# Transpositions in three column tiles and merged waits in the recurrence of a four-layer convolution network

## The edit

The matmul that turns `gated`, the one that turns `update`, and each matmul of the candidate's inputs become three, of 32 weight columns each, at columns 0, 32 and 64. VectorE's two waits before `gated` (for `reset` and for the hidden part of the candidate) become one on a semaphore that both raise. Its waits for `kept` and `less` before the new state become one in the same way, and the wait for the saved state moves ahead of `kept`.

```diff
-                    pe.matmul(slots, gru_wx[:, c, 2 * C:3 * C], x_norm_t[:, :, bass.ds(token, stride)].rearrange("p b t -> p t b"),
-                              start=(c == 0), stop=False, skip_group_check=True)
+                    for quad in range(C // 32):
+                        rows_q = slice(quad * 32, (quad + 1) * 32)
+                        pe.matmul(slots[rows_q, :, :], gru_wx[:, c, 2 * C + quad * 32:2 * C + (quad + 1) * 32],
+                                  x_norm_t[:, :, bass.ds(token, stride)].rearrange("p b t -> p t b"),
+                                  start=(c == 0), stop=False, skip_group_check=True)
...
                 def step(s, turn, ahead):
                     odd, t = turn % 2, turn % stride
-                    at_least(pe, less_ready, s)
+                    at_least(pe, parts_ready, 2 * s)
                     hidden(less, 0, R_PS, False, True).then_inc(r_done, 1)
                     at_least(pe, ht_ready, s)
-                    hidden(h_t[:, odd, :, :], 2, N_PS, True, True).then_inc(n_done, 1)
+                    hidden(h_t[:, odd, :, :], 2, N_PS, True, True).then_inc(factors_ready, 1)
                     hidden(h_t[:, odd, :, :], 1, Z_PS, False, True).then_inc(z_done, 1)
...
                     pe.wait_ge(gated_ready, s + 1)
-                    pe.matmul(PRE[turn // stride][:, t, :, :], gated, pick[:, :], start=False, stop=True,
-                              skip_group_check=True).then_inc(pre_done, 1)
+                    for quad in range(C // 32):
+                        rows_q = slice(quad * 32, (quad + 1) * 32)
+                        op = pe.matmul(PRE[turn // stride][rows_q, t, :, :], gated[:, rows_q], pick[:, :], start=False, stop=True,
+                                       skip_group_check=True)
+                    op.then_inc(pre_done, 1)
                     pe.wait_ge(update_ready, s + 1)
-                    pe.matmul(ZT, update, pick[:, :], start=True, stop=True).then_inc(zt_done, 1)
+                    for quad in range(C // 32):
+                        rows_q = slice(quad * 32, (quad + 1) * 32)
+                        op = pe.matmul(ZT[rows_q, :, :], update[:, rows_q], pick[:, :], start=True, stop=True)
+                    op.then_inc(zt_done, 1)
                     if ahead(1):
                         pe.wait_ge(x_ready, s + 2)
                         prepare(1 - odd)
-                        pe.wait_ge(kept_ready, s + 1)
+                        pe.wait_ge(parts_ready, 2 * s + 1)
                         hidden(kept, 0, R_PS, False, False)
...
                     act.wait_ge(r_done, s + 1)
-                    act.activation(reset, R_PS, ACT.Sigmoid).then_inc(reset_ready, 1)
+                    act.activation(reset, R_PS, ACT.Sigmoid).then_inc(factors_ready, 1)
...
-                    dve.wait_ge(reset_ready, s + 1)
-                    dve.wait_ge(n_done, s + 1)
+                    dve.wait_ge(factors_ready, 2 * (s + 1))
                     dve.tensor_tensor(gated, reset, N_PS, ALU.mult).then_inc(gated_ready, 1)
+                    at_least(dve, saved, s - 1)
                     dve.wait_ge(zt_done, s + 1)
-                    dve.tensor_tensor(kept[0:C, :, :], ZT, h_t[0:C, odd, :, :], ALU.mult).then_inc(kept_ready, 1)
+                    dve.tensor_tensor(kept[0:C, :, :], ZT, h_t[0:C, odd, :, :], ALU.mult).then_inc(parts_ready, 1)
                     dve.wait_ge(cand_ready, s + 1)
-                    dve.scalar_tensor_tensor(less[0:C, :, :], ZT, -1.0, cand, ALU.add, ALU.mult).then_inc(less_ready, 1)
-                    at_least(dve, saved, s - 1)
-                    dve.wait_ge(kept_ready, s + 1)
-                    dve.wait_ge(less_ready, s + 1)
+                    dve.scalar_tensor_tensor(less[0:C, :, :], ZT, -1.0, cand, ALU.add, ALU.mult).then_inc(parts_ready, 1)
+                    dve.wait_ge(parts_ready, 2 * (s + 1))
                     dve.tensor_tensor(h_t[0:C, 1 - odd, :, :], kept[0:C, :, :], less[0:C, :, :], ALU.add).then_inc(ht_ready, 1)
```

More of the change, by code:

```diff
@@ L933, in build @@
         PRE = [bank[4 + q][0:C, :].rearrange("p (t c b) -> p t c b", t=stride, b=IMAGES) for q in range(2)]
[L934 to L940, removed]
+        banks_clear, x_ready, x_used, r_done, z_done = (
+            sem("gr_banks_clear"), sem("gr_x"), sem("gr_x_used"), sem("gr_r"), sem("gr_z"))
+        factors_ready, update_ready, gated_ready, pre_done, cand_ready = (
+            sem("gr_factors"), sem("gr_update"), sem("gr_gated"), sem("gr_pre"), sem("gr_cand"))
+        zt_done, parts_ready, ht_ready, saved = (
+            sem("gr_zt"), sem("gr_parts"), sem("gr_ht"), sem("gr_saved"))
         with nc.Block() as block:
```

## The computation

```python
def _gru_dir(x, wih, whh, bih, bhh, reverse):
    if reverse:
        x = jnp.flip(x, 1)
    gx = jnp.einsum('blc,gc->blg', x, wih) + bih
    ...
    def step(hprev, gxt):
        gh = hprev @ whh.T + bhh
        r = jax.nn.sigmoid(gxt[:, :h] + gh[:, :h])
        z = jax.nn.sigmoid(gxt[:, h:2 * h] + gh[:, h:2 * h])
        n = jnp.tanh(gxt[:, 2 * h:] + r * gh[:, 2 * h:])
        hn = (1.0 - z) * n + z * hprev
        return (hn, hn)
    _, ys = jax.lax.scan(step, h0, jnp.swapaxes(gx, 0, 1))
```

## Where the time went without the edit

| what | value |
|---|---|
| device time, median of 3 runs | 1206.39 us (1205.8 to 1206.42) |
| profiled execution, its time | 1204.83 us |
| profiled execution, its span | 1203.0 us |
| PE busy | 1068.8 us (89%), 18494 matmuls |
| DVE busy | 629.7 us (52%) |
| ACT busy | 485.3 us (40%) |
| starts of successive gated products (L1050) | 700.54, 702.76, 704.98, 707.14 us |
| idle time of DVE before the 256 gated products | 144.4 us |
| idle time of ACT before the 256 tanh (L1035) | 106.3 us |

### Its profile

The page is one execution under the profiler, slowest core; times in us unless marked ns, Lnnn a source line. Parts: engine busy times, 40 slices in busy tenths (PEclk is TensorE's granted clock), DMA queues, the critical chain, the costliest instruction groups (busy, mean ns, idle before and its releaser), DMA issues. The chain is left out here.

```text
span 1203.0 us, 43371 instructions
## 1 busy us (share of the span) xinstructions
PE 1068.8 (89%) x18494; PEld 790.9 (66%) x18494; DVE 629.7 (52%) x2108; ACT 485.3 (40%) x1423; POOL 408.5 (34%) x1192
## 2 busy tenths in 40 slices
PE   2999999888886978999999999999999999778898
PEld 1999866566664655666666666666666666754557
DVE  8444744599987354333333333333333333988651
ACT  0122554577774534333333333333333333435243
POOL 6000021588786221333233223322332232553420
PEclk8999999999998987999999999999999999989999
DMA  5500000000000000000000000000000000041101
GB/s 197 125 1 2 1 1 1 1 3 2 2 2 1 1 1 3 3 4 3 4 4 3 4 4 3 3 4 4 3 4 3 3 4 3 1 59 24 39 14 40
DMA packets 13470, 17.53 MB, mean 15 GB/s; under 512 B 8873, under 2 KB 11676, under 8 KB 12926
## 3 DMA queue, kind: packets, MB, share of 16 engines
q1 hardware_dynamic: 12522, 12.49, 4.4%
q10 hardware_dynamic: 756, 2.28, 0.5%
HBM read 11.42 MB, written 1.57 MB: 11 GB/s over the span
## 5 line engine op out<-in xcount | busy, mean ns | idle before, releaser
L957 POOL COPY arena<-work 96x32 f32<-96x32 f32 x256 | 53.3, 208 | 397.6 <-DVE work L1058 397.6
L1030 ACT ACTIVATE scratch<-bank 128x96 f32<-128x96 f32 x256 | 64.4, 251 | 211.4 <-PE bank L978 211.4
L1052 DVE TENSOR_TENSOR scratch<-bank,work 96x64 f32<-96x64 f32 x256 | 56.5, 221 | 173.6 <-PE bank L1015 173.6
L1050 DVE TENSOR_TENSOR scratch<-scratch,bank 128x96 f32<-128x96 f32 x256 | 65.2, 255 | 144.4 <-PE bank L978 143.8
L971 PE MATMUL bank<-gru_wx,work 128*16 128x96 f32 x4096 | 134.7, 249 | 0.0
L978 PE MATMUL bank<-gru_wh,work 128*16 128x96 f32 x4096 | 134.5, 249 | 0.0
L978 PE MATMUL bank<-gru_wh,scratch 128*16 128x96 f32 x4096 | 134.4, 249 | 0.0
L1012 PEld LDWEIGHTS bank<-pick,scratch 128*96 128x96 f32 x512 | 71.0, 165 | 80.6 <-DVE scratch L1050 67.4
L1012 PE MATMUL bank<-pick,scratch 128*96 128x64 f32 x512 | 90.3, 258 | 37.1 <-DVE scratch L1050 36.9
L978 PEld LDWEIGHTS bank<-gru_wh,work 128*16 128x16 f32 x4096 | 76.1, 96 | 48.3 <-DVE work L1058 48.3
L1035 ACT ACTIVATE scratch<-bank 96x64 f32<-96x64 f32 x256 | 56.4, 220 | 106.3 <-PE bank L1012 106.3
(11 more groups left out here) (163 smaller groups left out, 2020.0 us busy)
## 6 DMA issues: line engine op xcount, KB each, us to landing
arena<-in_mix_b SPq DMA_DIRECT2D x8, 216.0 KB, 9.3
arena<-arena SPq DMA_DIRECT2D x36, 48.0 KB
arena<-in_x_nat ACTq DMA_DIRECT2D x4, 384.0 KB, 4.9
x<-in_x_win SPq DMA_DIRECT2D x1, 1536.0 KB
out_x<-x SPq DMA_DIRECT2D x8, 192.0 KB, 1.9
mix_w<-in_mix_w SPq DMA_DIRECT2D x1, 1296.0 KB, 12.4
gru_wih<-in_gru_wih SPq DMA_DIRECT2D x2, 432.0 KB
conv_k<-in_conv_k ACTq DMA_DIRECT2D x1, 672.0 KB, 7.8
```

What stands on the lines that cost most here:

```text
L1030: act.activation(reset, R_PS, ACT.Sigmoid).then_inc(reset_ready, 1)
L1050: dve.tensor_tensor(gated, reset, N_PS, ALU.mult).then_inc(gated_ready, 1)
```

## Forecast, written ahead of the run

The prediction took the recurrence's 256 serial steps, about 556 of 1203 us, to be set by one loop through less, reset, product, transposition and tanh. Sum: 1206.4 - 13 + 3 - 4 = 1192 us, range 1172 to 1215 us.

## On the chip

The kernel now needs 0.64% more time.

The changed kernel takes 1213.95 us (median of 4 runs, 1212.48 to 1215.01) against 1206.1 us before in the same comparison: a ratio of 1.0064, 95% interval 1.0049 to 1.0079. It is slower by 0.6%, where 1192 us and "faster" had been forecast. The span of the profiled execution went from 1203.0 to 1212.5 us.

The account below looks back on a forecast made before the run.

Parts of the forecast that it names:

- The loop: In the recurrence's 256 steps: less, reset matmuls, reset sigmoid, gated product, its transposition, tanh, back to less; shortening one link shortens all steps.
- The merged waits: At the gated product, the second wait instruction was taken to cost 0.05 us; removed in 256 steps, a gain of 13 us.
- the new state: At the new state the wait that comes last stays the same, so nothing was expected from merging waits there.
- The narrow transpositions: Transposing the gated product in six 32-column loads: 0.36 to 0.42 us against 0.38, losing about 0.01 us per step, 3 us.
- The narrow inputs: Candidate input matmuls in column tiles: the 0.16 us wait before their first load goes, perhaps 0.03 us in 124 steps, 4 us.
- The strongest rival: Six short transposition passes cost more than two long ones: 23 us over 256 steps, about 1216 us; chance of slower 0.22.
- Its last clause: End of the 1216 us rival: more time still if three reads of the candidate's strided inputs don't overlap; no size given.

## Review

### Why the prediction was wrong

The main cause of the slower kernel is that the candidate's input matmuls, cut into three column tiles, read the same scattered operand three times at once, and that this slows the other engines. Their moving operand takes values 1 KB apart. While the six passes run (0.54 us each in the mean, one over another within 0.89 us, in place of 0.66 us for the two wide ones), the reset sigmoid, the update sigmoid and the gated product take up to 0.60, 0.60 and 0.68 us in place of 0.25 us; product and reset sigmoid, one behind the other on the loop, grew by 52 us in sum. With only the reading order changed to runs of 8 neighbouring values (the values then are those of other images and positions), the stretch vanished and the kernel took 1161.25 us instead of 1213.95 us, 52.7 us less. With this part of the change alone the kernel took 1246.18 us against 1206.38 us.

Step by step:

- The loop was expected to run from less over reset, product, transposition and tanh back to less. The recurrence did set the time: from the first to the last of the 256 gated products it took 7.9 us more, the whole difference. But the loop closes another way. Less follows `kept` by 0.14 to 0.15 us in every step before, and `kept` follows the transposition of `update`; the tanh had ended 0.09 to 0.10 us before less started (0.24 us in one step).
- The merged waits were put at 0.05 us per step, 13 us, with nothing from the new state. With the merged and moved waits alone the kernel took 1198.84 us, 7.5 us less. The 0.05 us came from comparing the product's delay with the 0.09 us between the tanh's end and less, taken for the price of a single wait; less was held by `kept` there, and in two steps of the changed kernel it started 0.03 to 0.04 us after the tanh. So the product's delay fell by 0.11 us, from 0.14 to 0.03 us. By the semaphore updates in the traces 0.07 us of it are the second wait and 0.04 us come from the new state, which starts 0.11 us sooner and with it the hidden part of the candidate: that term had been put at nothing. Against this, the wait that was moved ahead of `kept` cost 0.07 us, as it became a second wait there. That move stood in the diff and was not priced.
- The narrow transpositions were expected to lose 0.01 us per step, 3 us in all. Added to the merged waits they took 6.8 us off. Steps without inputs fell from 2.12 to 2.01 us: the product of z and the old state, `kept`, starts 0.86 us after the gated product in place of 0.97 us, and less with it. The six passes had been put at 0.36 to 0.42 us from the columns that they load; they took 0.31 us, against 0.38 us for the two wide ones. In steps with inputs they lost, as long as the inputs were wide: 2.19 to 2.25 us, with 0.24 us of waiting for the wide matmul to be nearly over. That passage was not priced. With waits and narrow transpositions, and the inputs at full width, the kernel took 1192.04 us, the very number forecast for the whole change; that is chance.
- The narrow inputs were expected to gain 4 us. Here the forecast failed. The 0.16 us of idle time before their first load did go, as said, but beside the kernel with wide inputs this part cost 21.9 us. (Added in this order the three parts measure -7.5, -6.8 and +21.9 us, where -13, +3 and -4 us had been forecast.) The step that failed is that an operand's cost was looked for on TensorE only: the wide matmul's mean of 417 ns, against 291 ns for another wide one that reads 128 columns of the same tensor (the gate matmul of the stage after, in the trace before), already showed that the scattered reading is slow, and three such reads at once were priced at nothing on the other engines. Once the reads weren't scattered, steps with inputs took 2.01 us like the others, so the gain looked for in these steps was there, and larger than forecast.
- The strongest rival that had been named, 1216 us, came near the time for another reason: it took the six transposition passes to be slower than two, and they were faster. Only its last clause, three reads of the strided inputs, touched the cause.

What stays open is what exactly holds the other engines up. The stretched sigmoids read PSUM and write SBUF, the product reads both and writes SBUF, and it was not separated which of these accesses waits, nor why two thirds of GpSimd's copies were spared. The wide input matmul reads just as scattered, and beside it nothing is slowed (sigmoids at 250 to 251 ns), so it takes column tiles and a scattered operand together. How many tiles it takes was not tried. The Trainium skill, page "SBUF — State Buffer", section "Who interferes with whom", states that only the port pair shared by VectorE and GpSimd causes contention. The traces here disagree: ScalarE's sigmoids, which have no part in that pair, went from 0.25 to as much as 0.60 us beside these matmuls and back to 0.25 us when only the order of their reads changed, and the measurement decides. The same page of the Trainium skill, section "Specifications (TRN2)", gives SBUF 16-byte cachelines that need two hits or more for full bandwidth; the matmuls agree in kind, with a mean of 538 ns for scattered single values and 277 ns for runs of 8.

### What to carry to other kernels

Before a matmul is cut into column tiles, look at its moving operand: each tile reads it anew, and where it is scattered the cost falls on whatever else runs at that time, so look at the durations of the other engines' instructions beside it and not only at TensorE's. Look also at the widths of neighbouring matmuls: the passage from a wide one to narrow ones cost 0.24 us here, on the chain. Count waits per instruction, including the ones that are only moved: a second wait cost 0.07 us where the chain passed, and moving one to another link of the chain cost the same there. Before a gap is taken for the price of a wait, look whether the instruction was held by the one before it on its own engine.

### What the runs showed that was not expected

- Matmuls in three column tiles with a scattered moving operand slow ScalarE, VectorE and GpSimd: sigmoids from 0.25 to as much as 0.60 us, the gated product to as much as 0.68 us, and 79 of 248 GpSimd copies from 0.20 to as much as 0.48 us. One wide matmul with the same operand does not, nor do three narrow ones with runs of 8 values.
- On VectorE an instruction with one wait started 0.02 us after the last semaphore update that it waited for. With a second wait it was 0.09 us: at the product before, and at `kept` after the change, though its other wait had been met about 1 us earlier. With three waits, at the new state before, it was 0.12 us. Where the wait that was written first came last, in one step, two waits cost no more than one (0.02 us).
- Less started 0.14 to 0.15 us after `kept`, the instruction before it on VectorE, in all 256 steps before, so the end of the tanh did not decide when it ran.
- Six transposition passes of 32 columns took 0.31 us, two of 96 columns 0.38 us.
